# Down-projection bias of a routed expert layer: from a selector matmul on TensorE to an addend of VectorE's copy out of PSUM

**Profile.** The page is one execution under the profiler, slowest core; times in us unless marked ns, Lnnn a source line. Parts: engine busy times, 40 slices in busy tenths (PEclk is TensorE's granted clock), DMA queues, the critical chain, the costliest instruction groups (busy, mean ns, idle before and its releaser), DMA issues. The chain is left out here.

```text
span 489.5 us, 12195 instructions
## 1 busy us (share of the span) xinstructions
PE 355.7 (73%) x2936; PEld 293.4 (60%) x2937; DVE 301.5 (62%) x1312; ACT 238.6 (49%) x581; POOL 287.2 (59%) x354
## 2 busy tenths in 40 slices
PE   1126455554557989999998835999999999999300
PEld 1125454454554546666665512999999999999200
DVE  7622323232333588999998561777777777777297
ACT  0121121212122289888897323677777777777100
POOL 1777767776750012687888774366666566666461
PEclk9996755566688799999999556899999999999755
DMA  2153535354549000011111111233222222210194
GB/s 54 47 173 113 170 114 176 113 166 120 155 133 242 2 1 2 23 47 41 35 39 45 52 50 50 71 95 93 82 79 81 77 81 83 65 41 12 40 359 117
DMA packets 52968, 43.27 MB, mean 88 GB/s; under 512 B 7606, under 2 KB 49346, under 8 KB 52942
## 3 DMA queue, kind: packets, MB, share of 16 engines
q1 hardware_dynamic: 40558, 26.03, 19.1%
q0 software_dynamic: 8160, 14.84, 9.4%
q10 hardware_dynamic: 4224, 2.10, 1.5%
HBM read 30.15 MB, written 14.81 MB: 92 GB/s over the span
## 5 line engine op out<-in xcount | busy, mean ns | idle before, releaser
L421 POOL DMA_INDIRECT results<-row_mem,pair_i x95 | 93.3, 982 | 67.3 <-issue 51.8
L376 POOL DMA_INDIRECT grams_mem<-in_L_tok_emb,id_ring x96 | 92.4, 963 | 38.2 <-issue 24.4
L676 PE MATMUL bank<-row_mem,att_mem 128*128 128x128 f32 x760 | 101.9, 278 | 0.0
L676 PEld LDWEIGHTS bank<-row_mem,att_mem 128*128 128x128 f32 x760 | 93.9, 194 | 0.1
L1195 DVE SCALAR_TENSOR_TENSOR gramsT_mem<-bank,att_mem,gramsT_mem 128x128 f32<-128x128 f32 x190 | 57.9, 346 | 41.9 <-ACT gramsT_mem L827 38.5
L827 ACT ACTIVATE gramsT_mem<-bank,att_mem 128x128 f32<-128x128 f32 x190 | 59.3, 363 | 49.3 <-PE bank L676 49.3
L412 POOL DMA_INDIRECT regions<-row_mem,slot x64 | 63.0, 985 | 18.9 <-issue 15.2
L486 PE MATMUL bank<-ident,grams_mem 128*128 128x128 f32 x96 | 23.8, 419 | 61.9 <-DMA grams_mem<-in_L_tok_emb,id_ring 61.9
L690 PE MATMUL bank<-wd,gramsT_mem 128*128 x380 | 63.3, 289 | 0.0
L835 ACT ACTIVATE att_mem<-wgu_mem 128x516 f32 x95 | 60.0, 631 | 0.5 <-issue 0.4
L486 PEld LDWEIGHTS bank<-ident,grams_mem 128*128 128x128 f32 x96 | 17.8, 216 | 65.5 <-DMA grams_mem<-in_L_tok_emb,id_ring 42.0
(11 more groups left out here) (241 smaller groups left out, 633.3 us busy)
## 6 DMA issues: line engine op xcount, KB each, us to landing
grams_mem<-regions SPq DMA_DIRECT2D x95, 66.0 KB, 1.8
wgu_mem<-in_L_ffn_Wg SPq DMA_DIRECT2D x16, 256.0 KB
wgu_mem<-in_L_ffn_Wu SPq DMA_DIRECT2D x16, 256.0 KB
wd<-in_L_ffn_Wd SPq DMA_DIRECT2D x16, 256.0 KB
wgu_mem<-results SPq DMA_DIRECT2D x8, 512.0 KB, 7.5
regions<-pad_row SPq DMA_DIRECT2D x1, 2112.0 KB, 11.6
out_h<-h_all ACTq DMA_DIRECT2D x8, 256.0 KB, 2.6
grams_mem<-in_L_tok_emb,id_ring POOLq DMA_INDIRECT x96, 2.6
```

The lines of the kernel that those rows point to most:

```text
L376: pool.indirect_dma_start(grams[:, u, t, n, :], None, emb[n], bass.IndirectOffsetOnAxis(ap=id_ring[:, u, k:k + 1], axis=0))\
L421: pool.indirect_dma_start(results, bass.IndirectOffsetOnAxis(ap=pair_i[:, u, :], axis=0), yy[:, u % YR, :], None, bounds_check=NPAIR - 1, ...
L676: last = pe.matmul(bank[u % 2][:, c * P:(c + 1) * P], wr[:, u % WR, c * P:(c + 1) * P], xgT[:, u % 2, :], start=True, stop=True)
```

**Old kernel.**

| what | value |
|---|---|
| median of 3 runs | 490.08 us (489.34 to 490.23) |
| span of the profiled execution | 489.5 us |
| PE, weight load busy | 355.7, 293.4 us |
| DVE busy | 301.5 us |
| ACT, POOL busy | 238.6, 287.2 us |
| 350 to 400 us: PE, weight load busy | 50.00, 49.37 us |
| 350 to 400 us: DVE, ACT, POOL busy | 35.90, 36.25, 31.26 us |
| 350 to 400 us: granted TensorE clock | 1.00 |

**Reference program.**

```python
probs = softmax(x @ Wgate + bgate)                  # x: 4096 x 128, 32 experts
router_w, sel = top_k(probs, 2)
for e in experts:                                   # Wg, Wu: 128 x 256; Wd: 256 x 128
    h   = silu(x @ Wg_e + bg_e) * (x @ Wu_e + bu_e)
    acc = acc + w_e[:, None] * (h @ Wd_e + bd_e)    # bd_e: 128 numbers, not zero
```

**Modification.** The selector matmul and the splitting of the bias are gone. One DMA writes all 32 bias rows, repeated on all 128 partitions (2 MB written), into SBUF, once the attention no longer needs the weights and the `xsT` that share this memory. In the tile loop VectorE reads the tile's expert number from `tmap` into a register and adds that expert's row while it copies y out of PSUM. The filler matmuls read another tile.

```diff
+        stage_mem = sb("stage_mem", [P, NE * C], F32)
+        xsT = stage_mem[:, 0:NTOK // 2].bitcast(BF16)
...
+        bd_bc = stage_mem[:, :].rearrange("p (e c) -> p e c", c=C)
...
-            sp.dma_start(bias_f[:, 2 * FF:], bd).then_inc(sem("bias_in"), 16)
...
+            sp.wait_ge(sem("v_out"), B)
+            sp.dma_start(bd_bc[:, :, :], bd.rearrange("(a e) n -> a e n", a=1).to_broadcast([P, NE, C]))\
+                .then_inc(sem("bd_in"), 16)
...
-                    pe.matmul(bank[to][:, :], onesb[:, :], xsT[:, 0:512], start=True, stop=True)
+                    pe.matmul(bank[to][:, :], onesb[:, :], qkT3[:, 0:2, :].rearrange("p a n -> p (a n)"), start=True, stop=True)
...
-            pe.wait_ge(sem("bias3_made"), 1)
...
-                    pe.matmul(yb[:, 0:C], sel3[:, bass.ds(e, 1)].to_broadcast([3 * NE, P]),
-                              bias3[:, :], start=True, stop=False)
                     for c in range(FC):
                         last = pe.matmul(yb[:, 0:C], hhT[:, w, c * P:(c + 1) * P],
                                          wd[:, bass.ds(e, 1), c, :].rearrange("p a n -> p (a n)"),
-                                         start=False, stop=(c == FC - 1))
+                                         start=(c == 0), stop=(c == FC - 1))
...
-            dve.wait_ge(sem("bias_in"), 48)
-            chain(dve.tensor_copy(bias3[0:NE, :], bias_f[:, 2 * FF:]))
...
-            for i in range(3):
-                chain(dve.tensor_copy(sel3[i * NE:(i + 1) * NE, :], identb[0:NE, 0:NE]))
-            dve.sem_inc(sem("bias3_made"), 1)
...
                     after(dve, sem(f"y_sent{q}"), sent(i - YR, q))
-                    dve.tensor_copy(yy[:, w, :], bank[6 + w % 2][:, 0:C]).then_inc(sem("y_made"), 1)
+                    e = dve.value_load(tmap[0:1, bass.ds(i, 1)], min_val=0, max_val=NE - 1)
+                    dve.tensor_tensor(yy[:, w, :], bank[6 + w % 2][:, 0:C],
+                                      bd_bc[:, bass.ds(e, 1), :].rearrange("p a c -> p (a c)"), ALU.add).then_inc(sem("y_made"), 1)
...
+            dve.wait_ge(sem("bd_in"), 16)
             steps(dve, -1, 7, 10, XR, NTILE + 2, expert_tile)
```

More of the change, by code:

```diff
@@ L141, in build @@
         wgate = sb("wgate", [P, NE], F32)
-        wqkv = sb("wqkv", [P, 3, C], F32)
-        wproj = sb("wproj", [P, C], F32)
-        wemb = sb("wemb", [P, NG * C], F32)
+        stage_mem = sb("stage_mem", [P, NE * C], F32)
+        xsT = stage_mem[:, 0:NTOK // 2].bitcast(BF16)
+        held = NTOK // 2
+        wqkv = stage_mem[:, held:held + 3 * C].rearrange("p (g c) -> p g c", g=3)
+        wemb = stage_mem[:, held + 3 * C:held + 6 * C]
+        wembT = stage_mem[:, held + 6 * C:held + 9 * C].rearrange("p (n c) -> p n c", n=NG)
+        wT = stage_mem[:, held + 9 * C:held + 12 * C]
+        wproj = stage_mem[:, held + 12 * C:held + 13 * C]
+        wprojT = stage_mem[:, held + 13 * C:held + 14 * C]
+        rest = stage_mem[:, held + 14 * C:held + 16 * C]
+        bd_bc = stage_mem[:, :].rearrange("p (e c) -> p e c", c=C)
         rows7 = sb("rows7", [7, C], F32)
         cols7 = sb("cols7", [P, 7], F32)
-        wembT = sb("wembT", [P, NG, C], F32)
-        wT = sb("wT", [P, 3 * C], F32)
-        wprojT = sb("wprojT", [P, C], F32)
         qkT3 = sb("qkT3", [P, 3, 2 * C], BF16)
@@ L152, in build @@
         prT3 = sb("prT3", [P, 3, C], BF16)
-        rest = sb("rest", [P, 2 * C], F32)
         rest2 = sb("rest2", [P, 2 * C], F32)
@@ L181, in build @@
         xs = sb("xs", [P, 2, TPB, C + 1], BF16)
-        xsT = sb("xsT", [P, NTOK], BF16)
         gn = sb("gn", [P, C + 1], F32)
@@ L230, in build @@
         wd = sb("wd", [P, NE, FC, C], F32)
-        bias_f = sb("bias_f", [NE, 2 * FF + C], F32)
-        bias3 = sb("bias3", [3 * NE, C], BF16)
-        sel3 = sb("sel3", [3 * NE, NE], BF16)
+        bias_f = sb("bias_f", [NE, 2 * FF], F32)
         total = sb("total", [P, NE], BF16)
@@ L269, in build @@
         wr = late[:, spare:spare + WR * GU].rearrange("p (r n) -> p r n", r=WR)
-        bias_r = late[0:NE, spare:spare + C]
-        bias_m = att_mem[0:NE, 2 * (spare + C):2 * (spare + C) + C]
         bank = [ctx.enter_context(nc.psum_tensor(f"bank{i}", [P, 512], F32)) for i in range(8)]
@@ L463, in _ @@
             pe.transpose(bank[5][0:3, 0:C // 2].bitcast(BF16), col3[:, 0, :], identb[:, :]).then_inc(sem("bp_turned"), 1)
-            pe.wait_ge(sem("bias_in"), 48)
+            pe.wait_ge(sem("bias_in"), 32)
             for c in range(2 * FC):
```

**Estimate beforehand.** The prediction took the two-step wait from gate and up through `xgT` to bound the loop: 0.24 to 0.30 us more made 3.15 to 3.21 us, 1 to 4 us more over 95 tiles, so 492.0 us, range 486 to 497.

**Effect.** New time over old: 1.0206, so slower.

| | before | changed |
|---|---|---|
| median | 490.15 us (489.34 to 491.41, 4 runs) | 501.15 us (499.49 to 502.21, 4 runs) |
| profiled execution: span | 489.5 us | 497.4 us |
| first and last product `hhT` start | 308.14, 455.37 us | 305.45, 463.10 us |
| between them, by 94 steps | 147.23 us, 1.566 us a step | 157.65 us, 1.677 us a step |

The changed kernel is slower: the ratio is 1.0206, 95% interval 1.017 to 1.0242, or 11 us. The tile loop alone is 10.4 us longer in the profiled executions. The profiled execution of the changed kernel came to its loop 2.7 us early, so its span differs by less; the four kernels of the experiments, three of which have the same setup as the changed one, came there at 307.62 to 309.18 us, so an effect of the change on this start is not shown.

What follows compares the result with a forecast made beforehand.

Steps and rivals of the forecast that it cites:

- TensorE's 14 weight loads: Tile loop: back-to-back weight loads of 0.11 us each, 1.56 us a step before; without the selector's, 1.45 us.
- a ring across two steps: Tile loop: gate and up, SiLU, product, y, `xgT`, gate and up two tiles later; 2.91 us before, 3.15 to 3.21 after.
- the term for that read: VectorE, between product and add: register read and register operations, together 0.5 to 0.55 us, taken from ScalarE's durations.
- the load begins 0.1 us behind the product: VectorE's sequencer can begin the register read about 0.1 us after the first product starts.
- The prediction's sum: VectorE in the tile loop: with the read, the add starts near 352.60 to 352.65 us instead of 352.43.
- the second operand of the add: VectorE's add of the bias row: a second float32 operand costs 0.07 us more than a plain copy.
- Half of the ring: Tile loop: a step takes half of the two-step time of 3.15 to 3.21 us, so 1.575 to 1.605 us.
- The gain of the removed matmul: TensorE in the tile loop: one selector load less, 95 times 0.11 us, 10.5 us if nothing else binds.
- Outside the loop: Ahead of and behind the tile loop: no effect; splitting ended before gathered rows came, 2 MB load in a GpSimd-paced stage.
- The strongest way to the other side: Read hidden behind the two products: ring grows 0.07 us only, step 1.49 us, time 483 us; faster had chance 0.30.

**Why the prediction was wrong.**

The direction and the mechanism were right, the size was not: 492.0 us was predicted with a range up to 497, and the change took 501.15 us.

**What bounds the loop.** The prediction saw two bounds: TensorE's 14 weight loads of 0.11 us (1.56 us a step), and a ring across two steps, in which a gate and up waits for `xgT`, which VectorE makes only after the product that needs the gate and up two tiles earlier. It gave that ring 2.91 us. Both are borne out as lower bounds. Before, the load of gate and up never came closer than 0.17 us behind `xgT`; without the read, but with all the rest of the change, a step took 1.504 us against 1.566 us before; with the read inside, two steps that the ring bound took 3.31 us from load to load, where 2.91 us and the 0.40 us that the trace shows as added there make exactly that.

**The main cause** is the read of the tile's expert number into a register, in VectorE's stream between the product and `xgT`. Take it out of the changed kernel and the time falls from 2.06% above the kernel before (ratio 1.0206) to 1.8% below it (0.9823), and the loop by 16.3 us (157.65 to 141.37 us). Put it alone into the kernel before and that is 1.34% slower (1.0134), the loop 8.4 us longer. Leave it in and move it ahead of the wait for SiLU, and the kernel is 1.35% faster than before (0.9865); leave it and copy `xgT` ahead of it, 1.8% faster (0.9817). So the read costs by standing in the ring, and not wherever it stands.

**The step that failed** is the term for that read: "together 0.5 to 0.55 us", so that the add would start 0.17 to 0.22 us later than the copy did. The add started 0.89 us after the product on average instead of 0.53, so 0.37 us later, and 0.6 us later on one step in eight. At half of it a step, the missing 0.15 to 0.20 us are 7 to 9.5 us over 95 tiles. The estimate was taken from the same read on ScalarE (load 0.28 us, register operations 0.15 and 0.05 us), which left 0.02 to 0.07 us for all the rest. On VectorE 0.76 us pass on average from the start of the load to the start of the add: load 0.33 us, register operations 0.19, assertion 0.02, the address of the bias row 0.06, and 0.15 us in four gaps of 0.03 to 0.05 us, the largest item that was left out. The read alone in the kernel before put the copy 0.79 us behind the product, the read with the address put the add 0.89 us behind it. That the load begins 0.1 us behind the product was right for most steps (median 0.10, mean 0.14 us).

The prediction's sum is also off in itself: 0.1 us and 0.5 to 0.55 us behind a product at 351.90 us are 352.50 to 352.55 us, not the 352.60 to 352.65 us that it went on with. By its terms alone it would have been further off.

The Trainium skill, page "Advanced Engine Details and Errata", section "Sequencer and Instruction Queues" (Clock Domains), says that on trn2 a NOP of the same cycle count waits 25% longer on the Vector engine than on the others, and puts VectorE's sequencer at 0.96 GHz and ScalarE's at 1.2 GHz. The traces agree: 190 ns on VectorE to 152 ns on ScalarE for the register operations is 1.25, 23 to 18 ns for the assertion is 1.28. The load itself is 1.12 times as long (313 to 279 ns at the median), so this factor alone does not make the miss.

**The smaller terms.** The prediction charged 0.07 us for the second operand of the add, read off the spacing of the products. It cost nothing: with the read taken out, the add starts 0.53 us behind the product, `xgT` starts 0.20 us behind the add and ends 1.00 us behind the product, all as with the plain copy before. That this term was too large, by 3 us over the loop, hid a part of the miss on the read by luck. With the read in, `xgT` ended 1.38 us behind the product on average, which leaves the ring 0.38 us longer instead of 0.24 to 0.30, or (2.91 + 0.38) / 2 = 1.645 us a step. Measured are 1.677 us.

Half of the ring is a lower bound, which the prediction took for the value. Between 320 and 448 us the changed kernel took 1.68 us a step, and two steps are 1.89 us from the gate and up load to the product, 1.38 us from there to the end of `xgT`, and 0.09 us from there to the next load; where nothing else interferes the first is 1.86 and the last 0.05 us. 59 of the 76 steps had their gate and up load 0.05 us behind `xgT`; in 23 the first load of the down projection was late, each time 0.05 us behind TensorE's own register operation for the expert's weights. In the kernel before with the read alone the gap is larger: its ring makes (2.91 + 0.28) / 2 = 1.595 us, its 14 loads 1.56 us, and a step took 1.656; there 41 of 77 gate and up loads stood 0.05 us behind `xgT`, and TensorE's own register operation made a load late in 26 steps. What lengthens the other steps was not followed.

**The gain of the removed matmul.** 10.5 us were expected "if nothing else binds", which was right to doubt: with the read out the loop gained 5.9 us of them (1.504 us a step for 1.45), since the ring of 2.91 us then stands at the same 1.45 us a step, and in 54 of 85 steps the gate and up load stood 0.05 us behind `xgT`. Once `xgT` is copied ahead of the read the loop is 7.4 us shorter than before, at 1.488 us a step.

**Outside the loop** nothing was expected. Behind it nothing showed: from the last product to the end are 34.1 us before and 34.3 us after. The one profiled execution of the changed kernel began its loop at 305.45 us, 2.7 us earlier than before, but three kernels with the same setup began it at 307.62 to 309.18 us, so no effect on the part ahead of the loop is shown. The splitting of the bias had ended at 21.6 us and TensorE took up the first gathered rows at 21.3 us, so the two met, where the prediction had the splitting over before the rows came.

**The strongest way to the other side** was that the two products hide the read, with 483 us. They hid a part of it only: 0.53 of the 0.89 us. The same 483 to 486 us came as soon as the read was taken out or moved.

**What to carry to other kernels.**

When an instruction is taken from a full engine, look for the next ring of waits and its slack before counting the gain, and count in that ring every instruction that is moved, register reads and address arithmetic too, which no busy time shows: here they were seen only as "issue" ahead of the add and in the sequencer's own rows. Take their duration from the same engine, and count the gaps between them. A read whose result is known long ahead belongs ahead of a wait that the engine has anyway, or behind the copy that another engine waits for: here that turned 2.06% slower into 1.4 to 1.8% faster.

**What the runs showed of the hardware.**

A register read from SBUF with its range check, and an address formed from it, kept VectorE's next instruction back until 0.89 us after the products ahead of it had begun, where they keep it back 0.53 us by themselves. The load took 304 to 313 ns at the median and up to 559 ns. A float32 add of a PSUM and an SBUF operand of 128x128 let the next VectorE instruction start after 0.20 us, as a plain copy out of PSUM does, though products with two tensor operands and a scalar one start 0.27 us apart. A weight load of 128x128 float32 is counted busy for 0.19 us while the next starts 0.11 us after it, so a load that comes up to 0.08 us late leaves no idle time in the profile.
